# A two-layer expert product whose first layer turns its operands round: up weights stationary, tokens moving, no transpose between the layers

**Trace summary.** The page is one execution under the profiler, slowest core; times in us unless marked ns, Lnnn a source line. Parts: engine busy times, 40 slices in busy tenths (PEclk is TensorE's granted clock), DMA queues, the critical chain, the costliest instruction groups (busy, mean ns, idle before and its releaser), DMA issues.

```text
span 1419.7 us, 37926 instructions
## 1 busy us (share of the span) xinstructions
PE 1338.3 (94%) x13093; PEld 1083.9 (76%) x13093; DVE 865.8 (61%) x2396; ACT 830.5 (58%) x1946; POOL 683.7 (48%) x939
## 2 busy tenths in 40 slices
PE   6999999998799899999999799999985999999997
PEld 5777878776556566666666699999973999999996
DVE  5787888887632222333332588888874666666664
ACT  5787878876255545555553566666653555555543
POOL 4335655555643333333330558788856344444322
PEclk9999999998799999999999999999996999999999
DMA  5345454543179999999997233333323655554541
GB/s 149 97 124 124 115 116 102 125 94 62 35 147 183 186 177 171 177 175 177 181 174 146 81 96 97 95 91 91 98 59 73 155 146 142 146 147 129 142 124 54
DMA packets 299962, 177.58 MB, mean 125 GB/s; under 512 B 232094, under 2 KB 278400, under 8 KB 299780
## 3 DMA queue, kind: packets, MB, share of 16 engines
q1 hardware_dynamic: 278196, 140.44, 45.7%
q0 software_dynamic: 18608, 32.21, 8.9%
q10 hardware_dynamic: 2976, 2.52, 0.6%
HBM read 93.44 MB, written 31.97 MB: 88 GB/s over the span
## 4 chain that ended last, share of the span: by engine, by line
PE 78%; DVE 6%; ACT 4%; DMA 4%; issue 4%; POOL 3%; ACTq 0%; DVEq 0%; POOLq 0%; SPq 0%
PE psum L2465 15%; PE psum L1486 12%; PE psum L1506 12%; PE psum L2482 7%; PE psum L2007 4%; PE psum L1997 2%; PE psum L907 2%; PE psum L849 2%; PE psum L836 2%; PE psum L1917 2%; PE psum L1923 2%; PE psum L924 2%; PE psum L810 2%; PE psum L910 2%; PE psum L888 2%
## 5 line engine op out<-in xcount | busy, mean ns | idle before, releaser
L2465 PE MATMUL psum<-d_xT,d_w 128*128 128x256 f16 (+1 forms) x2304 | 221.5, 255 | 0.0
L1401 DVE SCALAR_TENSOR_TENSOR b_h<-b_hid,b_h 128x1024 f16<-128x1024 f32 x71 | 87.0, 1226 | 207.1 <-ACT b_h L1436 207.1
L2465 PEld LDWEIGHTS psum<-d_xT,d_w 128*128 128x128 f16 x2304 | 198.5, 98 | 18.8
L1506 PE MATMUL psum<-arena,b_hT 128*128 x1704 | 202.1, 276 | 6.4 <-DMA b_hT<-b_h 6.3
L1506 PEld LDWEIGHTS psum<-arena,b_hT 128*128 128x128 f16 x1704 | 167.9, 99 | 44.8 <-issue 10.2
L1486 PE MATMUL psum<-arena,b_xT 128*128 x852 | 197.0, 382 | 3.6 <-DMA b_xT<-b_x 2.3
L1311 POOL DMA_INDIRECT b_xg<-dram_normed,b_gi x71 | 69.9, 985 | 207.4 <-issue 137.4
L1486 PEld LDWEIGHTS psum<-arena,b_xT 128*128 128x128 f16 x852 | 83.7, 98 | 92.8 <-issue 9.0
L2553 ACT ACTIVATE d_sg<-psum 128x256 f32<-128x256 f32 (+1 forms) x192 | 66.9, 349 | 149.6 <-PE psum L2465 149.6
L2619 DVE SCALAR_TENSOR_TENSOR d_hf<-psum,d_sg 128x256 f32<-128x256 f32 (+1 forms) x192 | 71.6, 380 | 91.7 <-ACT d_sg L2553 84.1
L1429 ACT ACTIVATE b_hid<-psum 128x512 f32<-128x512 f32 x142 | 83.3, 596 | 62.2 <-PE psum L1486 60.9
(11 more groups left out here) (333 smaller groups left out, 2987.2 us busy)
## 6 DMA issues: line engine op xcount, KB each, us to landing
d_wst<-in_L_w SPq DMA_DIRECT2D x64, 384.0 KB
stage<-in_L_w SPq DMA_DIRECT2D x32, 512.0 KB, 5.1
dram_expert_rows<-b_ys SPq DMA_DIRECT2D x71, 128.0 KB
ctxT<-in_ctxT SPq DMA_DIRECT2D x64, 128.0 KB, 3.5
dram_normed<-xn SPq DMA_DIRECT2D x64, 128.0 KB, 4.5
x<-in_x SPq DMA_DIRECT2D x32, 128.0 KB, 4.6
dram_x<-xnew SPq DMA_DIRECT2D x32, 128.0 KB
c_x<-dram_x SPq DMA_DIRECT2D x32, 128.0 KB, 3.5
```

The costliest lines, as they stand in the source:

```text
L1401: dve.scalar_tensor_tensor(out=h16[:, p, 1, :], in0=hid[:, p, :], scalar=H_SCALE, in1=h16[:, p, 0, :], op0=ALU.mult, op1=ALU.subtract).the ...
L1506: i = pe.matmul(psum[:, 6 + p, 0:D], hT[:, p, ph_, c, :], weights(e, 2 + c // 4, pw, (c % 4) * D, D), start=(n == 0), stop=(n == len(terms ...
L2465: i = pe.matmul(psum[:, q, m * n:(m + 1) * n], w16[:, fc % RING, pw, col:col + P], xT[:, p, px, c, at:at + n], start=(k == 0), stop=(k == ...
```

**Starting point.**

- median of 3 runs: 1418.18 us (1417.35 to 1418.98)
- profiled execution: 1421.66 us, span 1419.7 us
- TensorE matmul busy: 1338.3 us (94%)
- TensorE weight load busy: 1083.9 us (76%)
- VectorE, ScalarE, GpSimd busy: 865.8, 830.5, 683.7 us
- up product, L1486, x852: 197.0 us busy, 382 ns each
- down product, L1506, x1704: 202.1 us busy, 276 ns each
- the stage's matmuls begin and end: 390.60 us, 777.2 us

**Task.**

```python
# T = 4096 tokens, D = 256, F_DIM = 1024, E = 8, TOPK = 2
logits = xf @ router_w.T
top_w, top_idx = jax.lax.top_k(jax.nn.softmax(logits, axis=-1), TOPK)
top_w = jax.nn.softmax(top_w, axis=-1)
combine = jnp.sum(jax.nn.one_hot(top_idx, E, dtype=xf.dtype) * top_w[..., None], axis=1)
h = jax.nn.silu(jnp.einsum('td,efd->tef', xf, w1))       # up
y = jnp.einsum('tef,edf->ted', h, w2)                    # down
y = y * expert_scale[None, :, None]
out = jnp.einsum('te,ted->td', combine, y)
```

**Patch.** In the up product the roles are swapped. Before, a 128x128 piece of the turned tokens was loaded into the array and 512 columns of weights streamed past it, which left the hidden tile with tokens on the partitions. After, a 128x128 piece of the up weights is loaded and the 128 turned tokens stream past it, which leaves the hidden features on the partitions, the layout that down's stationary operand needs; 8 output pieces of 6 terms make 48 matmuls. The hidden transpose, its tile and its semaphores are gone, and down reads `h16` itself. Down starts on the high part and takes its terms with the low part last, behind a wait of their own. Block 0's special order goes too.

```diff
--- before.py
+++ after.py
@@ -1269,7 +1269,7 @@
             x16 = sa("x16", [P, NT, 2, D], F16)
             xT = sa("xT", [P, NT, 2, DC, P], F16)
             h16 = sa("h16", [P, 2, 2, F], F16)
-            hT = sa("hT", [P, 2, 2, FC, P], F16)
+            hidT = lambda p, ph_: h16[:, p, ph_, :].rearrange("p (c t) -> p c t", c=FC)
             ys = sa("ys", [P, 2, D])
 
             t_steps, t_ready = psem("t_steps"), psem("t_ready")
@@ -1277,9 +1277,7 @@
             FIRST = 8
             g_ld, i_ld = [sem(f"b_gather{i}") for i in range(NX)], [sem(f"b_ids{i}") for i in range(NX)]
             xT_ld = [sem(f"b_xT{i}") for i in range(NT)]
-            hT_ld, y_st = load_sems("b_hT"), load_sems("b_store")
-
-            hT_high, xT_high = sem("b_hT_high"), sem("b_xT_high")
+            y_st = load_sems("b_store")
             xhi_ready, xlo_ready, up_done, silu_done, hi_done, lo_done, down_done, y_ready = (psem(f"b_{n}") for n in (
                 "xhi", "xlo", "up", "silu", "hi", "lo", "down", "y"))
 
@@ -1415,8 +1413,6 @@
                         act.wait_ge(g_ld[j % NX], nth(j, NX))
                         if due(j - NT + 1):
                             act.wait_ge(xT_ld[p], nth(j - NT, NT))
-                        if j == NT:
-                            act.wait_ge(xT_high, 16)
                         act.activation(x16[:, p, 0, :], xg[:, j % NX, :], ACT.Copy, scale=X_SCALE).then_inc(xhi_ready, 1)
 
                 def silu(j):
@@ -1430,9 +1426,7 @@
                                            scale=1.0 / (X_SCALE * W_SCALE)).then_inc(silu_done, 1)
                         act.wait_ge(silu_done, 2 * j + 2)
                         if due(j - 1):
-                            act.wait_ge(hT_ld[p], nth(j - 2))
-                        if j == 2:
-                            act.wait_ge(hT_high, 16)
+                            act.wait_ge(down_done, j - 1)
                         act.activation(h16[:, p, 0, :], hid[:, p, :], ACT.Copy, scale=H_SCALE).then_inc(hi_done, 1)
 
                 def y_out(j):
@@ -1470,40 +1464,30 @@
                         if j == FIRST:
                             pe.wait_ge(t_ready, 2)
                         e = expert[j] = pe.value_load(etab[0:1, j:j + 1], min_val=0, max_val=E - 1)
-                        if j == 0:
-                            pe.wait_ge(xT_high, 16)
-                        else:
-                            pe.wait_ge(xT_ld[j % NT], nth(j, NT))
+                        pe.wait_ge(xT_ld[j % NT], nth(j, NT))
                         if due(j - 1):
                             pe.wait_ge(silu_done, 2 * (j - 1))
+                        terms = [(c, a_, b_) for c in range(DC) for a_, b_ in ((0, 0), (1, 0), (0, 1))]
                         for half in range(2):
-                            terms = [(a_, b_, c) for c in range(DC) for a_, b_ in ((0, 0), (0, 1), (1, 0))]
-                            if j == 0:
-                                terms.sort()
-                            for n, (px, pw, c) in enumerate(terms):
-                                if j == 0 and half == 0 and n == 2 * DC:
-                                    pe.wait_ge(xT_ld[0], 16)
-                                i = pe.matmul(psum[:, 1 + 2 * p + half, :], xT[:, j % NT, px, c, :], weights(e, c, pw, half * 512, 512),
-                                              start=(n == 0), stop=(n == len(terms) - 1))
+                            for o in range(FC // 2):
+                                at = (half * FC // 2 + o) * P
+                                for n, (c, px, pw) in enumerate(terms):
+                                    i = pe.matmul(psum[:, 1 + 2 * p + half, o * P:(o + 1) * P], weights(e, c, pw, at, P), xT[:, j % NT, px, c, :],
+                                                  start=(n == 0), stop=(n == len(terms) - 1))
                             i.then_inc(up_done, 1)
 
                 def down(j):
                     if inside(j):
                         p = j % 2
                         e = expert.pop(j)
-                        if j == 0:
-                            pe.wait_ge(hT_high, 16)
-                        else:
-                            pe.wait_ge(hT_ld[p], nth(j))
+                        pe.wait_ge(hi_done, j + 1)
                         if due(j - 1):
                             pe.wait_ge(y_ready, j - 1)
-                        terms = [(c, a_, b_) for c in range(FC) for a_, b_ in ((0, 0), (0, 1), (1, 0))]
-                        if j == 0:
-                            terms.sort(key=lambda t: t[1])
+                        terms = [(c, 0, b_) for c in range(FC) for b_ in range(2)] + [(c, 1, 0) for c in range(FC)]
                         for n, (c, ph_, pw) in enumerate(terms):
-                            if j == 0 and n == 2 * FC:
-                                pe.wait_ge(hT_ld[0], 16)
-                            i = pe.matmul(psum[:, 6 + p, 0:D], hT[:, p, ph_, c, :], weights(e, 2 + c // 4, pw, (c % 4) * D, D),
+                            if n == 2 * FC:
+                                pe.wait_ge(lo_done, j + 1)
+                            i = pe.matmul(psum[:, 6 + p, 0:D], hidT(p, ph_)[:, c, :], weights(e, 2 + c // 4, pw, (c % 4) * D, D),
                                           start=(n == 0), stop=(n == len(terms) - 1))
                         i.then_inc(down_done, 1)
 
@@ -1515,40 +1499,18 @@
                 def transpose_x(j):
                     if inside(j):
                         p = j % NT
-                        if j == 0:
-                            sp.wait_ge(xhi_ready, 1)
-                            sp.dma_start_transpose(xT[:, 0, 0, :, :], x16[:, 0, 0, :]).then_inc(xT_high, 16)
-                            sp.wait_ge(xlo_ready, 1)
-                            sp.dma_start_transpose(xT[:, 0, 1, :, :], x16[:, 0, 1, :]).then_inc(xT_ld[0], 16)
-                            return
                         sp.wait_ge(xlo_ready, j + 1)
                         if due(j - NT + 1):
                             sp.wait_ge(up_done, 2 * (j - NT + 1))
                         sp.dma_start_transpose(xT[:, p, :, :, :].rearrange("p h c t -> p (h c) t"),
                                                x16[:, p, :, :].rearrange("p h d -> p (h d)")).then_inc(xT_ld[p], 16)
 
-                def transpose_h(j):
-                    if inside(j):
-                        p = j % 2
-                        if j == 0:
-                            sp.wait_ge(hi_done, 1)
-                            sp.dma_start_transpose(hT[:, 0, 0, :, :], h16[:, 0, 0, :]).then_inc(hT_high, 16)
-                            sp.wait_ge(lo_done, 1)
-                            sp.dma_start_transpose(hT[:, 0, 1, :, :], h16[:, 0, 1, :]).then_inc(hT_ld[0], 16)
-                            return
-                        sp.wait_ge(lo_done, j + 1)
-                        if due(j - 1):
-                            sp.wait_ge(down_done, j - 1)
-                        sp.dma_start_transpose(hT[:, p, :, :, :].rearrange("p h c t -> p (h c) t"),
-                                               h16[:, p, :, :].rearrange("p h f -> p (h f)")).then_inc(hT_ld[p], 16)
-
                 def store(j):
                     if inside(j):
                         sp.wait_ge(y_ready, j + 1)
                         sp.dma_start(tile(ys_d, j), ys[:, j % 2, :]).then_inc(y_st[j % 2], 16)
 
                 for j in range(-3, N_B + 2):
-                    transpose_h(j)
                     store(j - 2)
                     transpose_x(j + 3)
                     if j == N_B - 4:
```

**Estimate beforehand.** The prediction took TensorE's sequencer, computing addresses, to bound the first experts' stage at 7.5 us a block: 2.3 us x 71 = 163 us more, less 10 us of stalls, gives 1570 us, range 1515 to 1620.

**Effect.** Run time went up by 9.2%.

The changed kernel takes 1546.95 us (median of 10 runs, 1543.53 to 1549.24) against 1416.95 us for the kernel before on the same chip: a ratio of 1.0917, 95% interval 1.09 to 1.0935. It is 9% slower.

What follows compares the result with a forecast made beforehand.

Steps and rivals of the forecast that it cites:

- Direction and mechanism: First experts' stage: TensorE's sequencer, computing addresses, makes the kernel slower, 1570 us; slower was given 0.85.
- The price of a matmul with a new address: First experts' stage: address, weight load and matmul take TensorE's sequencer 128 ns, not the usual 109 ns.
- the streaming itself is nearly free: Up product: 48 matmuls of 128 columns take 2.75 us by streaming alone, 0.16 us more per block, 11 us in all.
- The rival: Up product, from the follow-up experiments: narrow matmuls are slow in themselves, block near 7.2 us, kernel near 1547 us; no chance given.
- The up term: Up product: 32 x 0.128 + 16 x (0.03 to 0.057) = 4.6 to 5.0 us a block, before 2.59 us.
- The down term: Down product: keeps its 16 addresses a block and stays at about 2.6 us.
- The reading of the expert's number: Each block of the first experts' stage: included in the block's forecast turn of 7.2 to 7.8 us.
- The sum: First experts' stage: up, down and the expert's number read make 7.2 to 7.8 us a block, 7.5 taken.
- The stalls given back: First experts' stage: two waits for a turned hidden tile go, about 6.4 + 3.7 = 10 us back.

**Why the prediction was right, and which of its terms were not.**

The main cause is the address work of TensorE's sequencer. A block's expert is in a register, so every new place in the weight arena costs one address computed in front of its matmul. With weights moving, 512 columns wide, the up product needed 8 of them; with weights standing still in pieces of 128 it needs 32. With the expert made a constant, so that no address is computed and all matmuls stay the same, the kernel took 1411.61 us and matched the kernel before, which took 1412.89 us beside it; the changed kernel took 1546.95 us against 1416.95 us. With the expert a constant in the down product alone, which leaves 32 addresses a block, it took 1458.62 us; with 48 (the change) 1546.95 us; with 72, an own place in the arena for every term, it took 1764.85 us.

Point by point, what the prediction said and what came of it:

- **Direction and mechanism held.** It forecast 1570 us (1515 to 1620) from the sequencer's pace; 1546.95 us came.
- **The price of a matmul with a new address held.** It was put at 128 ns, from block 0's down product before; the changed kernel shows 124 to 125 ns in every block, and the 128 ns were such steps with two longer ones among them.
- **That the streaming itself is nearly free held.** 48 matmuls of 128 columns were put at 2.75 us against 2.59 us for the 12 wide ones; with constant addresses they took 2.68 us. The rival, that the narrow matmuls are what is slow, falls with this run.
- **The up term was too high.** 4.6 to 5.0 us were forecast, about 4.1 us came. The prediction added 30 to 57 ns for each of the 16 matmuls that reuse an address. They cost nothing extra: three matmuls with two addresses start 124, 64 and 60 ns apart, 0.248 us together, which is two addresses' time. 16 x 0.248 = 3.97 us, and the rest is longer steps in between.
- **The down term was too low.** Down was said to stay at about 2.6 us; it went to about 3.1 us. Its 16 addresses are as many as before, but the change put its terms in another order, the eight with the low part last. So 16 terms with a new address now come one after another, and then eight without: 16 x 0.124 + 8 x 0.109 = 2.86 us. The first of them starts 0.23 us instead of 0.12 us after the last up matmul, and some steps are longer, which makes up the rest. Before, two terms with a new address and one without took turns, 0.248 us of addresses in 0.327 us of matmuls. Block 0 alone had the new order. Three down products, block 0's before, one before in the usual order, and one of the changed kernel:

```profile
400.21 3.08 PE L1506 MATMUL psum<-arena,b_hT 128*128 x24
...
427.67 2.81 PE L1506 MATMUL psum<-arena,b_hT 128*128 x24 [0.32 <-DMA b_hT<-b_h]
...
606.47 3.12 PE L1490 MATMUL psum<-arena,b_h 128*128 x24
```

  The one in the middle had waited for its tile, and its register operations began only then, so no lead of the sequencer hid them (the sequencer's instructions of this line, 424 to 430.4 us):

```profile
L1506 PEldq FUSED_REGOPS  x16: 46/46/46, 427.6 to 429.6; - x16
```

  The order explains why the same 16 addresses cost time now. No kernel with the change and the old order was run, so what it would give back of the 0.5 us a block is not shown.
- **The reading of the expert's number was not seen.** The prediction left it up to 0.2 us a block. In the changed kernel TensorE stood idle for "issue" before up for 0.3 us in the whole stage: the read falls under down's last eight terms, which need no address.
- **The sum, and luck in it.** The errors work against each other: 4.1 + 3.1 = 7.2 us a block (7.23 us over the stage), the lower edge of the forecast 7.2 to 7.8, where 7.5 was taken. That 0.27 us x 71 = 19 us is nearly all of the 23 us by which the point was too high. With down alone put right, the two products would have been forecast at 7.7 to 8.1 us. That the point came so close is partly luck.
- **The stalls given back held in kind and in size.** 10 us were forecast from two waits for the turned hidden tile. With the wide up product and the transpose left out, the kernel took 1405.99 us against 1412.89 us, by the ratio 9 us less (6 to 12). In the two profiled executions the stage differs by more, 386.6 against 371.1 us, so the stalls in a single trace should not be taken as every run's. Part of such a stall is clock: behind the wait of 3.96 us the granted clock was 0.50, the level of 1.2 GHz, and the matmuls came 213 ns apart instead of 109 (window, us, TensorE's busy us and count, clock, DMA share, GB/s):

```profile
495.00:500.30 5.30, 5.08 (x24) 0.50 0.86 168
```

Before the change TensorE's array was the limit, 5.12 of 5.21 us a block being columns at 2.4 GHz (12,288 of them); after it the array has the same columns and needs 5.3 us, and the sequencer's work sets 7.2 us. The Trainium skill, "TensorE: Matmul & The Clock Gate", section "Wait — 56ns, not 53.3ns?", says that with hardware decoding on, matmuls and weight loads are issued straight to the engine without the sequencer's processor. The runs fit that: without addresses these instructions keep the array's pace at 56 ns, and what slows it are the instructions between them.

**What to carry to other kernels.**

When weights are picked by a run-time index, count the distinct addresses per matmul and not only the columns: here one cost about 0.125 us with its matmul, so a matmul of 512 columns (216 ns) hides it and one of 128 (56 ns) does not. At 256 columns (109 ns) the order decides: terms that reuse an address, put between those with a new one, hid it here; put behind them all, they did not. Swapping the roles of the operands splits the weights into pieces of 128 and multiplies the addresses by four. A sequencer-bound stretch shows as a TensorE that is 95% busy and waits for nothing: compare the time between starts with the width of the matmul, count the register operations that the trace records for the line, and look for it first where a pipeline has just started and the sequencer has no lead.

**What the runs showed of the hardware that was not expected.**

- The sequencer's lead is carried across products, and it is limited. With addresses in the up product alone, seven of its register operations were done before its first matmul; its first 25 matmuls came at 56 ns and the last 21 at 92 ns. By sums the sequencer could have kept up: 32 x 0.124 us and 0.6 us for the read of the expert's number are 4.6 us a block, less than the array's 5.3 us, and yet a block took 5.99 us (425.0 us of stage). This is why taking 16 addresses out of down saved 88 us (1.24 us a block) where only down's own 0.5 us were expected.
- The read of a block's expert number is hidden behind matmuls that need no address. In the changed kernel it starts during down's last eight terms, and the next up product begins with five matmuls 55 ns apart (timeline, then the read as the trace records it between 606.5 and 609.4 us):

```profile
609.42 0.44 PE L1475 MATMUL psum<-b_xT,arena 128*128 128x128 f16 x5
...
L1466 PEldq TENSOR_LOAD <-etab x1: 297/297/297, 608.5 to 608.5; - x1
```

  With 72 addresses a block no such matmuls are left: TensorE stands idle for 0.6 us at the start of every up product, and 43 us of the run (0.6 x 71) lie there. The Trainium skill, "DMA: Bandwidth & Descriptors", section "Latency and other measured facts", gives `tensor_load` a floor of about 600 ns; the trace disagrees, as it records this load with 0.30 us (median), and the idle 0.6 us hold a register operation of 0.15 us and a semaphore wait besides.
- Where addresses set the pace of narrow matmuls, the lower clock costs nothing. With 72 addresses a block the clock fell at times, and the number of matmuls in 100 us did not. Two stretches of 3.3 us inside an up product of that run, one at each level of the clock, hold nearly the same number of matmuls (window, us, TensorE's busy us and count, clock, DMA share, GB/s):

```profile
700.00:800.00 100.00, 93.46 (x698) 1.00 0.17 41
900.00:1000.00 100.00, 94.20 (x704) 0.88 0.18 41
...
901.60:904.90 3.30, 3.29 (x26) 0.50 0.22 49
508.00:511.30 3.30, 3.25 (x27) 1.00 1.04 117
```

  The fall between 900 and 960 us lay in up products each time. A down product at the lower level, as behind the stall before the change, had its 256 columns every 213 ns, which is more than an address costs.
- Nearly every eighth step in an address-bound stretch is longer, mostly by 30 to 90 ns. What causes it was not tried and stays open.
